# Expert units split as partition times 4 plus chunk, in a routed feed-forward and attention kernel

### Which function is being tuned?

```python
x = x + 0.5 * ffn(layernorm(x), wr, br, W1, b1, W2, b2)
x = x + attention(layernorm(x), ...)          # 16 heads, linear attention with a gate
x = x + 0.5 * ffn(layernorm(x), wr, br, W1, b1, W2, b2)

def ffn(x, wr, br, W1, b1, W2, b2):           # 8 experts, 128 -> 512 -> 128
    expert_idx = mod(floor(x @ wr + br), 8)   # one expert for each token
    for e in range(8):
        h = relu(x @ W1[e] + b1[e])           # W1[e]: 128 x 512
        y = h @ W2[e] + b2[e]                 # W2[e]: 512 x 128
        out = where(expert_idx == e, y, out)
```

### Which lines change?

Hidden unit u of an expert was in chunk u // 128, at place u % 128. Now it is in chunk u % 4, at place u // 4. W2 and b1 are loaded to suit, and the first product picks a chunk's columns of W1 with a step of four. The load of W1, the second product's operands and the copies of blocks keep their form.

```diff
-            sp.dma_start(b1raw[:], b1_d.rearrange("e (c p) -> (e c) p", p=P)).then_inc(b1_in, 16)
+            sp.dma_start(blocks[:, :, B1:B1 + FC], b1_d.rearrange("e (p c) -> p e c", c=FC)).then_inc(b1_in, 16)
...
                 sp.dma_start(w2[:, e, :].rearrange("p (c d) -> p c d", c=FC),
-                             w2_d[e].rearrange("(c p) d -> p c d", p=P)).then_inc(w_in[1][e], 16)
+                             w2_d[e].rearrange("(p c) d -> p c d", c=FC)).then_inc(w_in[1][e], 16)
...
                     for c in range(FC):
-                        ins = MM(h_ps[t % 3][:, c, :], w[:, W1 + c * P:W1 + (c + 1) * P], xt[:, t % 3], start=True, stop=True)
+                        ins = MM(h_ps[t % 3][:, c, :], w[:, W1 + c:W1 + F:FC], xt[:, t % 3], start=True, stop=True)
...
             rank_tokens(0)
-            pe.wait_ge(b1_in, 16)
-            T(b1_ps, b1raw[:], ident32[0:E * FC, 0:E * FC]).then_inc(b1_turned, 1)
             find_sources()
...
             def expert_biases():
 
-                dve.wait_ge(b1_turned, 1)
-                V.tensor_copy(blocks[:, :, B1:B1 + FC], b1_ps.rearrange("p (e c) -> p e c", e=E))
+                dve.wait_ge(b1_in, 16)
                 dve.wait_ge(b2_in, 16)
```

More of the change, by code:

```diff
@@ L85, in build @@
         w1, w2 = blocks[:, :, W1:W1 + F], blocks[:, :, W2:W2 + F]
-        b1raw, b2raw = sb("b1raw", [E * FC, P]), sb("b2raw", [P, E, D])
+        b2raw = sb("b2raw", [P, E, D])
         wa = sb("wa", [P, 4, D])
@@ L147, in build @@
         r_ps = bank[6][:, 0:2 * E * TT].rearrange("p (a n) -> p a n", a=2)
-        b1_ps = bank[7][:, 0:E * FC]
         source_ps = bank[6][:, 2 * E * TT:2 * E * TT + NT]
@@ L177, in build @@
         consts_done, dve_step, pool_step = sem("consts_done"), sem("dve_step"), sem("pool_step")
-        b1_turned, bias_ready, wa_ready = sem("b1_turned"), sem("bias_ready"), sem("wa_ready")
+        bias_ready, wa_ready = sem("bias_ready"), sem("wa_ready")
         var_ready, pow_ready, rstd_ready = sem("var_ready"), sem("pow_ready"), sem("rstd_ready")
```

### Where does the old version spend its time?

The page is one execution under the profiler, slowest core; times in us unless marked ns, Lnnn a source line. Parts: engine busy times, 40 slices in busy tenths (PEclk is TensorE's granted clock), DMA queues, the critical chain, the costliest instruction groups (busy, mean ns, idle before and its releaser), DMA issues.

```text
span 235.7 us, 3545 instructions
## 1 busy us (share of the span) xinstructions
PE 142.0 (60%) x995; PEld 124.3 (53%) x995; DVE 111.2 (47%) x543; ACT 72.7 (31%) x231; POOL 107.7 (46%) x119
## 2 busy tenths in 40 slices
PE   0011459999998608743886598400006999999920
PEld 0000249999997603432655375200006999999910
DVE  1989504343655202523275768986000546555520
ACT  2055014434342100640443256240002343443400
POOL 8220477773000068871875520277740064645460
PEclk9999999999999975995699979755555899999985
DMA  5956959689875213399111000012827999995000
GB/s 143 307 205 188 285 180 368 137 307 279 313 264 229 87 25 42 101 280 198 22 22 24 0 1 3 1 68 90 314 90 207 331 304 287 304 321 227 14 22 0
DMA packets 29923, 38.85 MB, mean 165 GB/s; under 512 B 3380, under 2 KB 23769, under 8 KB 29904
## 3 DMA queue, kind: packets, MB, share of 16 engines
q1 hardware_dynamic: 25360, 32.88, 42.5%
q0 software_dynamic: 4544, 5.74, 10.7%
HBM read 12.06 MB, written 9.25 MB: 90 GB/s over the span
## 4 chain that ended last, share of the span: by engine, by line
PE 41%; DMA 15%; POOL 15%; DVE 14%; issue 7%; ACT 3%; SPq 1%; POOLq 1%; ACTq 0%; DVEq 0%
PE bank L581 19%; PE bank L592 15%; DMA rows<-sorted,pos 7%; POOL rows L356 7%; POOL sorted L375 5%; PE bank L563 2%; DVE stats L719 2%; DMA xin<-y,source 2%; POOL rs L342 2%; DMA rows<-in_L_attn_x 2%; DVE norm L725 2%; PE bank L552 1%; ACT rows L439 1%; DMA stage<-blocks 1%; DMA sorted<-rows,pos 1%
## 5 line engine op out<-in xcount | busy, mean ns | idle before, releaser
L356 POOL DMA_INDIRECT rows<-sorted,pos x16 | 25.1, 1569 | 31.9 <-DMA sorted<-ybuf 28.3
L384 POOL DMA_INDIRECT out<-ybuf,xin x23 | 22.6, 982 | 31.8 <-DVE ybuf L1013 28.2
L454 ACT ACTIVATE xt<-bank 128x128 f32<-128x128 f32 x46 | 13.0, 286 | 62.0 <-PE bank L563 62.0
L349 POOL DMA_INDIRECT xin<-y,source x23 | 22.4, 973 | 20.4 <-DVE source L934 13.7
L563 PE MATMUL bank<-ident,xin 128*128 128x128 f32 x46 | 13.7, 302 | 26.2 <-DMA xin<-sorted 20.4
L342 POOL TENSOR_TENSOR rs<-var,minus_half 128x2 f32<-128x2 f32 (+4 forms) x10 | 12.2, 1216 | 31.2 <-DVE var L737 31.1
L997 DVE TENSOR_SCALAR hid<-bank,blocks 128x128 f32<-128x128 f32 x32 | 9.0, 344 | 34.0 <-PE bank L581 34.0
L719 DVE BATCH_NORM_STATS2 stats<-rows 128x6 f32<-128x128 f32 x48 | 11.0, 279 | 23.7 <-DMA rows<-sorted,pos 18.5
L563 PEld LDWEIGHTS bank<-ident,xin 128*128 128x128 f32 x46 | 7.1, 154 | 26.8 <-DMA xin<-sorted 21.0
L581 PE MATMUL bank<-xt,blocks 128*128 128x128 f32 x128 | 21.1, 318 | 0.2 <-ACT xt L454 0.2
L581 PE MATMUL bank<-xt,stage 128*128 128x128 f32 x144 | 19.2, 276 | 1.3 <-DMA stage<-blocks 1.0
(11 more groups left out here) (165 smaller groups left out, 298.9 us busy)
## 6 DMA issues: line engine op xcount, KB each, us to landing
stage<-blocks SPq DMA_DIRECT2D x18, 578.0 KB, 3.8
spare<-blocks SPq DMA_DIRECT2D x12, 578.0 KB, 4.2
sorted<-empty_row SPq DMA_DIRECT2D x1, 2990.0 KB, 14.3
xin<-sorted SPq DMA_DIRECT2D x23, 130.0 KB, 3.3
blocks<-in_L_ffn_W SPq DMA_DIRECT2D x4, 512.0 KB, 8.0
blocks<-in_L_ffn_W SPq DMA_DIRECT2D x8, 256.0 KB, 5.1
sorted<-ybuf SPq DMA_DIRECT2D x23, 64.0 KB, 3.5
rows<-in_L_attn_x SPq DMA_DIRECT2D x4, 256.0 KB, 3.8
```

Of the source, the lines that this page charges most:

```text
L349: G.indirect_dma_start(xin[:, t % XIN, 0:D], None, y_d, bass.IndirectOffsetOnAxis(ap=source[:, t:t + 1].bitcast(U32), axis=0)).then_inc(xi ...
L356: G.indirect_dma_start(xres[:, j, :], None, sorted_d[0], bass.IndirectOffsetOnAxis(ap=pos[:, j:j + 1].bitcast(U32), axis=0), compute_op=AL ...
L384: G.indirect_dma_start(out_d.rearrange("b s d -> (b s) d"), bass.IndirectOffsetOnAxis(ap=xin[:, t % XIN, ID:ID + 1].bitcast(U32), axis=0), ...
L454: A.activation(xt[:, t % 3], xt_ps[t % 2], ACT.Copy).then_inc(s["xt_copied"], 1)
```

### What were the times without the change?

| what | value |
|---|---|
| time, median of 2 runs | 237.75 us (235.57 to 239.92) |
| the profiled execution: its own time, and its span | 237.44 us, 235.7 us |
| TensorE matmul busy | 142.0 us, 60% of the span |
| TensorE weight load busy (beside the matmuls) | 124.3 us, 53% |
| VectorE, GpSimd, ScalarE busy | 111.2 us, 107.7 us, 72.7 us |
| chain that ended last, first product and second product | 19% and 15% of the span |
| chain that ended last, all of PE, and all DMA | 41% and 15% |
| first pass, 45 to 65 us: PE busy, granted clock, DMA share | 20.00 of 20.00 us, 1.00, 0.87 |

### What happened to the run time?

Run time went up by 15.2%.

The kernel with the change takes 271.66 us (271.21 to 272.12, 2 runs) against 237.75 us before, 34 us more. The ratio of 1.152, with a 95% interval of 1.147 to 1.158, compares fast runs alone, which the run of 239.92 us before was not; against the other run before, 235.57 us, the change costs 36 us.

What follows compares the result with a forecast made beforehand. TensorE was taken to bound both expert passes. From 237.75 us, 1 us came off for W2's loads finishing sooner, with nothing for the stride or b1, giving 236.8 us, range 233.5 to 252.

Steps and rivals of the forecast that it cites:

- TensorE bounds both passes, and a load is paid for only where it outlasts the distance between two records: Both expert passes: product waits on product from the second tile, a record every 0.11 us; 192 ns loads run beside matmuls.
- The load has slack, and the stride uses it up without setting the pace, so nothing is added: First product's 368 weight loads: fully hidden before, the stride of four only uses up their slack; nothing added.
- The price from VectorE: VectorE's reduction: strided columns took 0.37 us, contiguous ones 0.28, an estimate of 0.09 us on 128 elements.
- its rival, that the strided load sets the pace: First product: 0.03 us unhidden on 368 loads adds 11 us (248); all showing, 33 (270). Slower by over 2%: chance 0.42.
- W2 and b1 take 1 us off: First gather, 5.15 us on the path: W2's longer packets finish sooner, 1 us off; b1's turn and load change nothing.

### Why was the prediction wrong?

The main cause of the measured slowdown, 34 us by the medians, is one operand. The first product's weight load, with a step of four columns, takes 0.233 us where a record of the contiguous one comes every 0.111 us, and TensorE is the bound in both expert passes. With this stride put alone into the kernel before, the kernel took 272.97 us where that one took 235.81; with the load made contiguous and all else of the change kept, it took 232.58 us.

- **TensorE bounds both passes, and a load is paid for only where it outlasts the distance between two records.** Right in the main. That distance grew to the length of the load, and with matmuls of twice the columns eight loads still took 1.94 us. The chain of the kernel before goes from product to product only from the third tile of a pass on, not from the second, and the last tiles of pass 1 waited for other things too.
- **The load has slack, and the stride uses it up without setting the pace, so nothing is added.** This is the step that failed. The strided load does set the pace: at the full clock each of 368 records costs 0.122 us more. The prediction had the distance of 0.111 us, but no length of the load by itself: the 192 ns of a load record, more than that distance, do not give it. The slack was guessed and counted as enough. In a run with a step of two columns the load already uses it all (a record every 0.118 us), and a step of four needs twice that.
- **The price from VectorE.** A reduction there took 0.09 us more for 128 strided elements. The prediction used it only for its rival, that the strided load sets the pace, which gave 33 us and a time of 270 us if all of it showed. The time came out near that by luck: the surplus on TensorE is 0.122 us per record, on 368 records 44.9 us, and about 10 us of it do not appear in the 34.7 us between the two profiles.
- **Where those 10 us went.** The two expert passes are longer by 17.6 and 20.3 us in place of 22.4 each. At the end of pass 1 the first product of the kernel before (line 581) had waits (us in total, times, longest):

```profile
PE bank L581 <- DMA stage<-blocks: 1.0, 1, 1.0
PE bank L581 <- ACT hid L463: 0.5, 2, 0.2
PE bank L581 <- ACT xt L454: 0.4, 1, 0.4
```

  The kernel after has none there. And the first tiles of pass 2 run at the lower clock, where the matmul itself takes about as long as the strided load. The windows of the kernel before, and in the last line the start of pass 2 in the kernel with the stride alone (stretch, length, busy of each engine, granted clock, DMA share, GB/s):

```profile
179.40:183.30 3.90, 3.90 (x19) 3.90 (x19) 0.00 (x0) 1.59 (x6) 0.00 (x0) 0.50 0.89 258
186.00:220.00 34.00, 34.00 (x307) 34.00 (x306) 18.88 (x72) 14.17 (x55) 16.61 (x17) 1.00 0.81 274
195.20:199.50 4.30, 4.30 (x19) 4.25 (x19) 0.00 (x0) 1.58 (x6) 0.00 (x0) 0.50 0.93 297
```

  TensorE had stood idle for 20.4 us ahead of the first window and for 20.1 us ahead of the last, and the granted clock in both is 0.50, the level of 1.2 GHz. The second tile's first product there, in the chain of the kernel before and then of the kernel with the stride alone:

```profile
181.69 1.71 PE bank L581 x8
```

```profile
197.69 1.85 PE bank L581 x8
```

  At this clock the stride costs 0.14 us for a tile, at full clock 0.97 us. In the kernel after the first three tiles of pass 2 pay 1.1 us in place of 2.9. In pass 1 the first tiles are as slow (2.08, 1.71 and 1.01 us before, 2.24, 1.85 and 1.74 after) and save as much, but the granted clock reads 1.00 there, so why is not shown. Outside the passes the kernel after is 3.2 us shorter by the profiles.
- **W2 and b1 take 1 us off.** Right in direction and a little small: without the stride the rest of the change is worth 0.5 to 1.4%, 1.2 to 3.2 us of 235.81. About 1 us is the shorter wait for the first gather (5.15 us before, 4.01 after; 4.84 with the stride alone, where W2 and b1 load as before). That W2 brings it was argued, and not tried apart from b1. The load of b1 in pieces of 16 bytes delayed nothing that was seen.

The Trainium skill, "Advanced Engine Details and Errata", section "SBUF Cachelines", states that SBUF has lines of 16 bytes, that at least two hits on a line are needed to absorb its latency, and that a different line per access costs. The runs agree on the unit: one FP32 element per 16 bytes costs 0.233 us for a load at a step of 16 bytes and 0.238 us at a step of 32. Two per line already take half the time of one per line, 0.118 us.

### What carries over to other kernels?

An operand's step is not free on TensorE because it is hidden today: in these runs a weight load hid only while it was shorter than the matmul beside it, 0.111 us with 128 moving columns, and a step of two columns (0.118 us) was already over that. Choose the split of a dimension so that the weight load stays contiguous, or has at least two FP32 elements in every 16 bytes, before the DMA's runs are made longer; here the rest of the change was worth 1 to 3 us and the stride alone cost 37. Before counting on slack, find the load's own length, for example by a run in which the moving side alone is changed.

### What did the runs show of the hardware that was not expected?

The time of an FP32 weight load of 128 columns fits the number of 16-byte pieces that it touches, 1.82 to 1.86 ns each: 0.118 us at a step of two columns, 0.233 at four, 0.238 at eight. If nothing else bounds it, a contiguous load, with 32 pieces, would take about 0.06 us by that rate; this is an estimate, and no run shows a contiguous load that sets the pace.

The strided load takes the same at either level of TensorE's clock: eight records took 1.85 us at a granted clock of 0.50 and 1.86 at 1.00, in the kernel with the stride alone. Eight records with the contiguous load took 1.71 and 0.89 us.

Strided weight loads run beside matmuls on the same rows of the array: eight took 1.94 us whether the matmuls moved 128 or 256 columns.
